# A graph and expert network on one core: the shared expert computed with fixed weights and split x

## The edit

The first product of the shared expert is turned round. The weights, split in a high and a low part (SH1, SL1), are stationary; the turned x, split as well (XTH, XTL), moves. There are nine units: three spans of nodes (500, 500, 250) by three groups of 128 channels, each with a gate and an up half, 24 products a unit. The result has channels on the partitions, so that the activations (TH, TL) need no turning before the second product, which is three fp32r products as well. Biases of the first product are folded into the clamps and scales of each channel. The combine weights are laid out in three groups of rows (81), so that one fp32r product adds the second biases. The gate's logits take three fp32r products. The routing's steps on VectorE are placed between the units; the second product of the shared expert comes after all the units, and the routed blocks have counters of their own.

```diff
+            sp.wait_ge(mean_ps, FT * len(SPLITS))
+            sp.dma_start(SR1[:, :, :], a["sw1"].rearrange("(f p) n -> p f n", p=128)).then_inc(load["sw1"], 16)
+            sp.dma_start(SR2[:, :, :], a["sw2"].rearrange("(f p) n -> p f n", p=128)).then_inc(load["sw2"], 16)
+            with nc.allow_non_contiguous_dma(reason="small table"):
+                sp.dma_start(sc[:, SB1:SB1 + 2, :], a["sb1"].rearrange("p (k c) -> p k c", k=2)).then_inc(load["sb1"], 16)
...
+                if isinstance(b, int):
+                    if b == 0:
+                        sp.wait_ge(su_ready, NU)
+                    elif b < FREE:
+                        sp.wait_ge(tl_ready, NU)
+                    else:
+                        sp.wait_ge(y_done, EARLY)
+                else:
                     sp.wait_ge(y_done, ahead)
...
+            pool.wait_ge(sw1_hi, 1)
+            pool.tensor_tensor(SL1[:, :, :], SR1[:, :, :], f32(SH1[:, :, :]), ALU.subtract).then_inc(sw1_ready, 1)
...
+            for n in range(NU):
+                c0, w = SPLITS[n // 3]
+                pool.wait_ge(th_ready, n + 1)
+                pool.tensor_tensor(TL[:, n % 3, c0:c0 + w], st[:, n % 3, 0:w], f32(TH[:, n % 3, c0:c0 + w]), ALU.subtract
+                                   ).then_inc(tl_ready, 1)
+            pool.wait_ge(su_ready, NU)
...
+            act.wait_ge(load["sw1"], 16)
+            nc.scalar.copy(SH1[:, :, :], SR1[:, :, :]).then_inc(sw1_hi, 1)
+            act.wait_ge(load["sw2"], 16)
+            nc.scalar.copy(SH2[:, :, :], SR2[:, :, :]).then_inc(sw2_hi, 1)
...
-                if f % 2 == 0:
-                    act.wait_ge(xtp_ready, n + 1)
-                    nc.scalar.copy(xt[:, f, c0:c0 + w], PS[:, n % 4, 0:w]).then_inc(xt_act, 1)
+                act.wait_ge(xtp_ready, n + 1)
+                nc.scalar.copy(XTH[:, f, c0:c0 + w], PS[:, n % 4, 0:w]).then_inc(xt_hi, 1)
...
+            def shared_sigmoid(n):
+                c, w = n % 3, SPLITS[n // 3][1]
+                act.wait_ge(sg_clip, n + 1)
+                if n >= 3:
+                    act.wait_ge(tl_ready, n - 2)
+                if n == 0:
+                    act.wait_ge(sc_ready, 6)
+                nc.scalar.activation(st[:, n % 3, 0:w], sg[:, n % 2, 0:w], ACT.Sigmoid, scale=acts[:, NEXP:NEXP + 1, 0],
+                                     bias=sc[:, SAB, c:c + 1]).then_inc(s_sig, 1)
+                act.wait_ge(su_clip, n + 1)
+                nc.scalar.activation(su[:, n % 2, 0:w], su[:, n % 2, 0:w], ACT.Identity, scale=acts[:, NEXP:NEXP + 1, 1],
+                                     bias=sc[:, SUB, c:c + 1]).then_inc(s_up, 1)
+            def shared_hi(n):
+                c0, w = SPLITS[n // 3]
+                act.wait_ge(s_t, n + 1)
+                nc.scalar.copy(TH[:, n % 3, c0:c0 + w], st[:, n % 3, 0:w]).then_inc(th_ready, 1)
...
+            for n in range(NU):
+                shared_sigmoid(n)
+                shared_hi(n)
+                if n == 2:
+                    for part in range(3):
+                        combine_hi(part)
...
-                pe.wait_ge(xt_act, 2 * (s + 1))
-                pe.wait_ge(xt_dve, 2 * (s + 1))
+                pe.wait_ge(xt_lo, FT * (s + 1))
                 for f in range(FT):
-                    mm = nc.tensor.matmul(PS[0:NEXP, 5 + s, 0:w], gw[:, f, :], xt[:, f, c0:c0 + w],
-                                          start=(f == 0), stop=(f == FT - 1))
+                    for h, (wt, x) in enumerate(((gwh, XTH), (gwl, XTH), (gwh, XTL))):
+                        mm = nc.tensor.matmul(PS[0:NEXP, 5 + s, 0:w], wt[:, f, :], x[:, f, c0:c0 + w],
+                                              start=(f == 0 and h == 0), stop=(f == FT - 1 and h == 2))
...
+            def shared_up(n):
+                s, c = n // 3, n % 3
+                c0, w = SPLITS[s]
+                if n == 0:
+                    pe.wait_ge(sw1_ready, 1)
+                if n == 2:
+                    pe.wait_ge(lgt_ready, len(SPLITS))
+                if n >= 3:
+                    pe.wait_ge(sg_clip, n - 2)
+                    pe.wait_ge(su_clip, n - 2)
+                if n == 5:
+                    pe.wait_ge(cwt_lo, 3)
+                for h in range(2):
+                    cols = slice(h * INTER + c * 128, h * INTER + (c + 1) * 128)
+                    for f in range(FT):
+                        for j, (wt, x) in enumerate(((SH1, XTH), (SL1, XTH), (SH1, XTL))):
+                            mm = nc.tensor.matmul(PS[:, PAIRS[n % 3][h], 0:w], wt[:, f, cols], x[:, f, c0:c0 + w],
+                                                  start=(f == 0 and j == 0), stop=(f == FT - 1 and j == 2))
+                mm.then_inc(su_ready, 1)
+            shared_up(0)
             for t in range(NT):
                 if t % 4 == 0:
...
-            def shared_up(k, p, t, between=None):
-                up_bank_free(p)
-                for h in range(2):
-                    if h and between:
-                        between()
-                    for f in range(FT):
-                        mm = nc.tensor.matmul(PS[0:NP, 2 * k + h, 0:INTER], xt[:, f, t * NP:(t + 1) * NP],
-                                              SW[:, f * H2 + h * INTER:f * H2 + (h + 1) * INTER],
-                                              start=(f == 0), stop=(f == FT - 1))
-                mm.then_inc(hb_ready, 1)
...
-            def shared_down(k, p, t):
-                pe.wait_ge(tt_ready, p + 1)
-                for j in range(3):
-                    nc.tensor.matmul(PS[0:NP, 6 + k, :], tt[:, k, j, 0:NP], SW[:, O_W2 + j * D:O_W2 + (j + 1) * D],
-                                     start=(j == 0), stop=False)
-                nc.tensor.matmul(PS[0:NP, 6 + k, :], cwt[:, t * NP:(t + 1) * NP], b2m, start=False, stop=True
+            def turn_combine(part):
+                t0, t1, bank, o = CWT_PARTS[part]
+                for t in range(t0, t1):
+                    mm = nc.tensor.transpose(PS[0:KC, bank, o + (t - t0) * NP:o + (t - t0 + 1) * NP], cw[0:NP, t, :],
+                                             ident[0:NP, 0:NP])
+                mm.then_inc(cw_ps, 1)
+            def shared_down(t):
+                s = min(t // 4, 2)
+                pe.wait_ge(tl_ready, 3 * (s + 1))
+                if t == 0:
+                    pe.wait_ge(sw2_ready, 1)
+                    pe.wait_ge(b2_ready, 1)
+                if t == 1:
+                    pe.wait_ge(su_clip, NU)
+                if t >= 2:
+                    pe.wait_ge(z_added, t - 1)
+                nodes, bank = slice(t * NP, (t + 1) * NP), 7 - t % 2
+                for c in range(3):
+                    for j, (x, wt) in enumerate(((TH, SH2), (TH, SL2), (TL, SH2))):
+                        nc.tensor.matmul(PS[0:NP, bank, :], x[:, c, nodes], wt[:, c, :], start=(c == 0 and j == 0),
+                                         stop=False)
+                nc.tensor.matmul(PS[0:NP, bank, :], cwt[:, nodes], b2s[0:KC, :], start=False, stop=True
                                  ).then_inc(y_done, 1)
...
-            pe.wait_ge(load["sw"], 48)
-            shared_up(0, 0, 0)
-            shared_up(1, 1, 1)
+            for n in range(1, 4):
+                shared_up(n)
...
-            for t in range(NT):
-                s = min(t // 4, 2)
-                n, o = CWT_BANKS[s]
-                mm = nc.tensor.transpose(PS[0:NEXP + 1, n, o + t * NP - SPLITS[s][0]:o + (t + 1) * NP - SPLITS[s][0]],
-                                         cw[0:NP, t, :], ident[0:NP, 0:NP])
-            mm.then_inc(cw_ps, 1)
-            pe.wait_ge(load["b2"], 16)
-            turn_act(0, 0, NP)
-            pe.wait_ge(cwt_ready, 1)
-            shared_down(0, 0, 0)
-            for p in range(2, EARLY):
-                shared_up(p % 2, p, p, lambda: turn_act((p - 1) % 2, p - 1, NP))
-                if p == 3:
-                    pe.wait_ge(slots_ready, 1)
-                    for i in range(ASSIGN):
-                        mm = nc.tensor.matmul(PS[:, 4, 0:2 * NB], ohr[0:NP, i, :],
-                                              ohb[0:NP, i, :, :].rearrange("p a b -> p (a b)"),
-                                              start=(i == 0), stop=(i == ASSIGN - 1))
-                    mm.then_inc(table_ps, 1)
-                if p >= 3:
-                    pe.wait_ge(z_added, p - 2)
-                shared_down((p - 1) % 2, p - 1, p - 1)
+            pe.wait_ge(su_clip, 3)
+            for part in range(3):
+                turn_combine(part)
+            for n in range(4, 7):
+                shared_up(n)
+            pe.wait_ge(slots_ready, 1)
+            for i in range(ASSIGN):
+                mm = nc.tensor.matmul(PS[:, 4, 0:2 * NB], ohr[0:NP, i, :], ohb[0:NP, i, :, :].rearrange("p a b -> p (a b)"),
+                                      start=(i == 0), stop=(i == ASSIGN - 1))
+            mm.then_inc(table_ps, 1)
+            for n in range(7, NU):
+                shared_up(n)
+            for t in range(NT - 1):
```

(150 more changed lines are left out.)

121 lines of the change are left out of this document (66 added, 55 removed).

## What the kernel has to compute

```python
x = x + gnn0(layernorm(x)); x = x + ffn0(layernorm(x)); x = x + gnn1(layernorm(x))
xf = layernorm(x)
def swiglu5(h, alpha, gate_scale, up_shift, gate_clamp_raw, up_clamp_raw):
    g = clip(h[..., ::2], -softplus(gate_clamp_raw), softplus(gate_clamp_raw))
    u = clip(h[..., 1::2], -softplus(up_clamp_raw), softplus(up_clamp_raw))
    return g * sigmoid(g * alpha) * gate_scale * (u + up_shift)
z = swiglu5(xf @ shared_w1 + shared_b1, *shared_act) @ shared_w2 + shared_b2
w, idx = top_k(softmax(xf @ gate_w + gate_b), 2)
w = w / sum(w)
cw = sum(one_hot(idx, 16) * w)
he = einsum('nd,edh->enh', xf, expert_w1) + expert_b1
oe = einsum('enh,ehd->end', swiglu5(he, *expert_act), expert_w2) + expert_b2
return x + einsum('ne,end->nd', cw, oe) + z
```

## The kernel as it stood

| | |
|---|---|
| time, median of 3 (lowest to highest) | 960.8 us (959.14 to 961.04) |
| the profiled execution: time, span | 960.47 us, 958.7 us |
| PE busy | 853.6 us, 89% of the span |
| DVE busy | 496.2 us, 52% |
| ACT busy | 234.1 us, 24% |
| POOL busy | 104.8 us, 11% |
| chain that ended last | PE 78%, DVE 13%, ACT 4%, issue 3% |
| mean granted TensorE clock | 0.899 |

### One profiled run, no edit

How to read it: one execution, slowest core, us unless ns; L and a number is a source line. 1 busy time by engine, 2 the same in 40 slices (tenths; PEclk the granted TensorE clock), 3 DMA queues, 4 the chain that set the end, 5 groups by cost and what they waited for, 6 DMA issues and landing times.

```text
span 958.7 us, 12310 instructions
## 1 busy us (share of the span) xinstructions
PE 853.6 (89%) x3638; PEld 571.3 (60%) x3639; DVE 496.2 (52%) x919; ACT 234.1 (24%) x483; POOL 104.8 (11%) x163
## 2 busy tenths in 40 slices
PE   4997699999999958958999777799989999999994
PEld 2554468888888845647888543454445555555551
DVE  7997681331341587993134757734334443443341
ACT  2555321331331104442210221001112211221221
POOL 2000000000000300000000001010013233333321
PEclk9555679999999977969999778899999999999997
DMA  4600000000000010000100310062169849763442
GB/s 139 163 1 1 1 1 1 0 1 1 1 1 1 28 46 0 1 1 0 44 1 4 116 72 35 0 227 95 39 234 316 283 76 335 235 179 66 101 112 33
DMA packets 32119, 71.64 MB, mean 75 GB/s; under 512 B 4124, under 2 KB 4374, under 8 KB 32074
## 3 DMA queue, kind: packets, MB, share of 16 engines
q1 hardware_dynamic: 25802, 56.36, 16.9%
q0 software_dynamic: 6272, 14.68, 7.7%
HBM read 96.85 MB, written 12.72 MB: 114 GB/s over the span
## 4 chain that ended last, share of the span: by engine, by line
PE 78%; DVE 13%; ACT 4%; issue 3%; ACTq 1%; DMA 0%; DVEq 0%; POOL 0%; SPq 0%; POOLq 0%
PE PS L895 19%; PE PS L1114 16%; PE PS L925 9%; PE PS L1147 7%; PE PS L829 5%; PE PS L1018 5%; PE PS L1100 4%; PE PS L964 3%; PE PS L1132 2%; PE PS L1124 1%; ACT CTR L624 1%; PE PS L1087 1%; DVE XN L1226 1%; PE PS L1060 1%; PE PS L1134 1%
## 5 line engine op out<-in xcount | busy, mean ns | idle before, releaser
L895 PE MATMUL PS<-CTR,YH 125*128 125x500 f32 (+1 forms) x480 | 167.0, 363 | 3.8 <-DVE YL L1396 3.4
L895 PE MATMUL PS<-CTR,YL 125*128 125x500 f32 (+1 forms) x480 | 165.2, 359 | 0.0
L1114 PE MATMUL PS<-WB,YF 128*128 x448 | 158.2, 497 | 5.0 <-DVE YF L1680 2.3
L1114 PEld LDWEIGHTS PS<-WB,YF 128*128 128x128 f32 x448 | 81.2, 191 | 72.2 <-issue 28.2
L895 PEld LDWEIGHTS PS<-CTR,YH 125*128 125x128 f32 x480 | 92.1, 192 | 22.5 <-DVE YL L1396 9.9
L895 PEld LDWEIGHTS PS<-CTR,YL 125*128 125x128 f32 x480 | 92.6, 193 | 12.6
L829 PE MATMUL PS<-ET 125*128 125x130 f16 x494 | 70.9, 289 | 12.4 <-DVE ET L1279 6.8
L1147 PE MATMUL PS<-WB,YF 128*128 x168 | 78.5, 604 | 0.7 <-ACT YF L771 0.7
L1429 DVE TENSOR_TENSOR ZL<-PS,ZH 128x500 fp32r<-128x500 f32 (+1 forms) x36 | 21.1, 591 | 93.2 <-ACT ZH L674 93.2
L829 PEld LDWEIGHTS PS<-ET 125*128 125x128 f16 x494 | 40.1, 116 | 43.9 <-ACT CTR L624 23.6
L1100 PE MATMUL PS<-SW,XTF 128*125 128x384 f32 x160 | 57.6, 507 | 0.0
(11 more groups left out here) (327 smaller groups left out, 1226.9 us busy)
## 6 DMA issues: line engine op xcount, KB each, us to landing
WB<-in_w SPq DMA_DIRECT2D x28, 1536.0 KB
WB<-in_w SPq DMA_DIRECT2D x28, 768.0 KB
WB<-in_b SPq DMA_DIRECT2D x28, 384.0 KB
X<-in_x SPq DMA_DIRECT2D x1, 2500.0 KB
xn_dram<-XN SPq DMA_DIRECT2D x1, 2500.0 KB
out<-X SPq DMA_DIRECT2D x10, 250.0 KB
WNEXT<-in_W SPq DMA_DIRECT2D x2, 1024.0 KB, 15.5
SW<-in_w SPq DMA_DIRECT2D x1, 1536.0 KB, 6.5
```

The costliest lines, as they stand in the source:

```text
L895: mm = nc.tensor.matmul(dest, lhs, rhs, start=(t == 0 and h == 0), stop=(t == NT - 1 and h == 1))
L1114: mm = nc.tensor.matmul(PS[:, 2 * k + h, 0:INTER], xgt[:, k, f, :], WB[:, bass.ds(off + (f * H2 + h * INTER), INTER)], start=(f == 0), sto ...
```

## On the chip

New time over old: 0.961, so faster.

The changed kernel took 922.74 us (median, 921.09 to 926.65) against 960.54 us for the kernel before on the same chip: a ratio of 0.961, 95% interval 0.958 to 0.964, 37.8 us less. Forecast were 923 us and a range of 915 to 934.

A forecast was written before the change was run, and what follows sets the result against it. TensorE was taken to bound the last part. Savings of 29 us (its work), 1.5 (gate) and 10 (idle time) made 40, less 2 for new waits: 960.8 - 38 = 923 us, range 915 to 934.

The forecast's parts named there:

- TensorE's own saving: Shared expert with its turnings and biases: TensorE's work falls from 93 to 64 us, 29 us less.
- The claim about the path: Shared expert: all 29 us saved on TensorE shorten the time, since it works without gaps once routing is through.
- the idle time to be won back: Routing stretch: of some 18 us lost to idling and slow products, 9 to 11 us come back.
- two terms that the sum had left at nothing: Entry into the routed blocks, and their loop with the tail: no gain entered; the routed loop was to stay unchanged.
- The failed step: Shared expert on TensorE: 29 us less work, all of it counted as time saved.
- The second term: Routing stretch: TensorE's idle time filled by seven long units, 9 to 11 us back, 10 in the sum.
- the 18 us that it took as lost: Routing stretch and loop entry before the change: TensorE busy 30.4 of 38 us, eight products taking 4.78 and 4.52 us.
- 2 for new waits: Handovers in the changed kernel: 2 us taken off the summed gain of 40 us.
- The two waits that were forecast at 2 and 5 us: TensorE waits 2 us for combine-weight banks, 5 us before the second final product because VectorE owes three units' clamps.
- The gate was to save 1.5 us: Gate's logits: the change saves some 1.5 us more, added to the sum.
- their loop stays as it is: Routed blocks: the loop stays as it is, so no gain was counted there.
- The feared case: Routing stretch: VectorE becomes the limit, nine units each 4.5 us longer, eating 40 us, leaving 963 us; slower: chance 0.03.

## Looking back

### Why the prediction was right in its total, and where its steps missed

The forecast was 923 us, the time 922.7 us. The direction was right, and so was the size of TensorE's own saving. The claim about the path was wrong, the idle time to be won back was put too high, and two terms that the sum had left at nothing made up for it. That the sum came out to the microsecond is luck.

The main cause of the gain is the new arrangement: the whole first product of the shared expert now runs on TensorE while VectorE works out the routing, and the activations need no turning. By difference it is worth 22 to 25 of the 38 us; part of that is that the routing's steps stand between the clamps, without which (the routing in one piece ahead of them) the changed kernel took 934.3 us, 8.9 us more. The cheaper products are the smaller part, 13 to 16 us. With the bias product alone back in f32 the changed kernel took 933.9 us, 8.6 us more than unedited beside it; with the expert's two products back in f32 it took 929.3 us, 4 to 7 us more. By the traces 13 us of it lie in the ten final products, as the second product of a tile with its biases is called here: 2.33 us instead of 2.57 + 1.05. The two edits weren't run together, so this sum is an estimate. And with cheap products in the kernel before, and its order, turnings and f32 bias product kept, the time was 952.8 us, only 7.1 us less.

TensorE's own work was to fall from 93 to 64 us. It did: six units of 5.5 and three of 2.8 us, and ten final products of 2.33 us, make 64.7 us. The Trainium skill, "FP8 and Floating Point Precision", TensorE Precision Notes, says that true FP32 takes four passes through the array. The traces agree: three f32 products of 512 columns take 2.58 us, three fp32r ones 0.70 us, 3.7 times less. Three fp32r products for one f32 product therefore save only a fifth; most of the saving in the final products is the bias product, which needs no split in three since its low parts sit in extra rows of the same product: 0.23 us for 1.05.

**The failed step: "29 us less, and all of it lies on the path".** It doesn't. With the shared expert's products put back to f32 in the new order the nine units together cost some 9 us more, and VectorE's last clamp came 65.3 us after the start of the first unit, where it comes after 64.4 and 64.3 us with the cheap ones: 1 of the 9 us showed. From the end of the first unit to the last clamp VectorE is the limit, with ScalarE's sigmoids between its steps: the routing's short steps and the nine units' clamps and activations stand in one line there. What TensorE saves in that stretch turns into waiting: its waits in this part were 8.6 and 10.0 us in two executions with the cheap products and 5.1 us with the f32 ones. Only what TensorE does after the last clamp is on the path.

The second term was idle time and half clock under the routing, put at 9 to 11 us to be won back, less 2 for new waits. The rows that it named don't add up to the 18 us that it took as lost: 7.6 us idle and two groups of products 2.2 and 1.9 us too long make 11.7. From the gate's last product to the first routed block TensorE idled 12.7 us in the kernel before and 8.7 and 10.1 us in two executions of the changed one: 3 to 4 us came back, and the mean clock there went from 0.94 to 0.90 and 0.92. The two waits that were forecast at 2 and 5 us were there, 1.3 to 1.5 us for the combine weights' banks and 5.8 to 7.4 us ahead of the second final product. Not forecast was the clock: after a wait of 1.3 us and a table product of forty short products it was at 0.50 for up to 8 us, and after the long wait for up to 5 us more.

The gate was to save 1.5 us. From the first transposition of x to the end of the gate's last product it took 14.3 and 13.4 us in two executions, instead of 14.6: 0.3 to 1.2 us. The high and low parts of x are made one after the other there, on ScalarE and then VectorE, which before took turns.

What filled the gap was the routed blocks, of which the forecast said that their loop stays as it is. From the first routed block's start to the fourth's the kernel before took 32.3 us, the changed one 25.9 us in the execution at 922.6 us, 6.4 us less. But 3.9 us of this is the tenth tile's turning, second product and biases, which in the kernel before stand between the first two blocks and now ahead of the first; only 2.5 us are new. The loop and the tail behind the fourth block took 2.3 us less. Both were read from traces and not run by themselves, and the cause of the 2.3 us is open. By the two traces that makes the whole: the first routed block starts at 659.0 instead of 688.2 us (29.2), the tenth tile's work (3.9), the entry (2.5), the loop and the tail (2.3), 37.9 us in all.

The turnings of the activations that fell away (0.3 us a tile, 3 us) were not run by themselves, and how the 22 to 25 us of the arrangement divide among its parts isn't shown. The feared case, VectorE as the limit, was real from 578 to 638 us, but what it took away was the first product's saving, not the whole gain.

Moving the last clamps ahead of the tables, to be rid of the 5.8 us wait, made the changed kernel slower, 931.2 us against 925.4 for the unedited one beside it. The tables came 10 us later, and the fourth block's weights, which are issued behind ten stores of the output in the same queue, landed late: TensorE waited 7.0 us for them and took 5.48 us at half clock for what takes 2.83.

### What to carry to other kernels

Before a saving on one engine is added to the sum, ask until which moment another engine sets the time; count only the work that comes after it. Idle time that a change is to win back is best read as a difference of two traces, and a piece of work that merely moves across the boundary of a stretch has to be counted on one side only. In split arithmetic look first at the small products that can put their low parts into spare rows of one product: there one fp32r product stood for one f32 product (0.23 us for 1.05), where the big ones need three (2.10 us for 2.58). When a wait is taken away by moving work on another engine, list everyone who waits for what is now later, the queues that issue transfers among them.

### What the runs showed of the hardware

Whether a product contracts 81 or 128 rows doesn't show in its time: 0.23 us for 512 columns over 81 rows, and 2.09 us for nine over 128.

fp32r products of 250 columns follow one another at 0.116 us, while the load of the weights of each has a record of 0.19 us; a load longer than a product didn't hold the products up. Those of 500 columns take 0.228 us. The Trainium skill, "TensorE: Matmul & The Clock Gate", Back-to-back issue gap, gives N / 2.4 + 2.5 ns for the gap of a single matmul at full clock. Estimated by this formula, they would be 0.211 and 0.107 us; the measured ones are 8 to 9% above, and they decide.

The f32 bias product over 17 rows costs more than its own kind, and so do the products behind it, whatever their type. It took 1.05 us, where f32 products of 512 columns over 128 rows take 0.86 each (2.58 for three). The group of products behind it took 0.2 us longer than the same group elsewhere: 2.78 against 2.58 us in f32 in the kernel before, 2.31 against 2.12 us there with fp32r products, and 2.30 against 2.10 us in the changed kernel, once with the f32 bias product and once with the fp32r one. Whether the few rows or the type bring this, no run shows.

TensorE's clock can fall to half while its busy time is full. In the changed kernel forty products of 72 columns behind a wait of 1.3 us took 7.8 us, and 6.6 in another execution, against 4.4 us in the kernel before; the granted clock was 0.50 from 618 to 626 us, with TensorE busy for all of it, and 0.75 in the other execution. With the shared expert's products in f32 there was no wait ahead of them, and the clock stayed at 1.00.
